# MLP linears of a Mamba-2 + quantized-LoRA MLP kernel: products with rounded values first, those with remainders last, each with its own wait

### What is the reference?

```python
def _qlora_linear(x, q, scale, bias, la, lb):
    w = _dequant(q, scale)
    base = jnp.einsum('btd,od->bto', x, w) + bias
    lora = jnp.einsum('btr,or->bto', jnp.einsum('btd,rd->btr', x, la), lb)
    return base + lora
...
h = x
for blk in range(3):
    i0, i1 = (2 * blk, 2 * blk + 1)
    y = _qlora_linear(h, qweights[i0], scales[i0], biases[i0], lora_a[i0], lora_b[i0])
    y = _layernorm(y, ln_gamma[blk], ln_beta[blk])
    y = jax.nn.gelu(y, approximate=False)
    y = _qlora_linear(y, qweights[i1], scales[i1], biases[i1], lora_a[i1], lora_b[i1])
    h = y + h
```

### What was edited?

In the first linear, the two bias products of a half come first, then for both token tiles all products with `ahi`, then those with `alo`, half kd by half; the single wait for both remainders becomes one for both rounded values, ahead of everything, and one for each remainder. In the second linear, the four products with `ahi` come first and the two with `alo` last, each `kd` with its own wait. The number of products is the same. Each slot has five more wait statements (two became seven).

```diff
                 if half == 0:
-                    pe.wait_ge(h_lo, 2 * n + 2)
-                for b in (2 * half, 2 * half + 1):
-                    to = lin[u][half][:, (b % 2) * DM:(b % 2 + 1) * DM]
-                    nc.tensor.matmul(to, rowsel[:, :], bias3[:, m, :], start=True, stop=False, skip_group_check=True)
-                    passes = [(kd, a, ww) for kd in range(KD) for a, ww in ((ahi, whi), (ahi, wlo), (alo, whi))]
-                    for j, (kd, a, ww) in enumerate(passes):
-                        last = nc.tensor.matmul(to, a[u][:, kd, b * P:(b + 1) * P], ww[:, 2 * m, kd, :],
-                                                start=False, stop=j == len(passes) - 1, skip_group_check=True)
+                    pe.wait_ge(h_hi, 2 * n + 2)
+                for b in pair:
+                    nc.tensor.matmul(to(b), rowsel[:, :], bias3[:, m, :], start=True, stop=False, skip_group_check=True)
+                for b in pair:
+                    for kd in range(KD):
+                        for ww in (whi, wlo):
+                            nc.tensor.matmul(to(b), ahi[u][:, kd, b * P:(b + 1) * P], ww[:, 2 * m, kd, :],
+                                             start=False, stop=False, skip_group_check=True)
+                for kd in range(KD):
+                    if half == 0:
+                        pe.wait_ge(h_lo, 2 * n + kd + 1)
+                    for b in pair:
+                        last = nc.tensor.matmul(to(b), alo[u][:, kd, b * P:(b + 1) * P], whi[:, 2 * m, kd, :],
+                                                start=False, stop=kd == KD - 1, skip_group_check=True)
                 last.then_inc(first_done, 1)
...
-                if o == 0:
-                    pe.wait_ge(g_lo, 2 * n + 2)
-                passes = [(kd, ww, a) for kd in range(KD) for ww, a in ((whi, ahi), (wlo, ahi), (whi, alo))]
+                passes = [(kd, ww, ahi) for kd in range(KD) for ww in (whi, wlo)] + [(kd, whi, alo) for kd in range(KD)]
                 for j, (kd, ww, a) in enumerate(passes):
+                    if o == 0 and ww is whi:
+                        pe.wait_ge(g_hi if a is ahi else g_lo, 2 * n + kd + 1)
                     last = nc.tensor.matmul(lin[u][o][:, :], ww[:, 2 * m + 1, kd, o * P:(o + 1) * P], a[u][:, kd, :],
                                             start=j == 0, stop=j == len(passes) - 1)
                 last.then_inc(second_done, 1)
```

More of the change, by code:

```diff
@@ L1497, in first_linear, with to @@
                 u, m = n % UNITS, block_of(n)
+                pair = (2 * half, 2 * half + 1)
+                def to(b):
+                    return lin[u][half][:, (b % 2) * DM:(b % 2 + 1) * DM]
                 if half == 0:
-                    pe.wait_ge(h_lo, 2 * n + 2)
-                for b in (2 * half, 2 * half + 1):
-                    to = lin[u][half][:, (b % 2) * DM:(b % 2 + 1) * DM]
-                    nc.tensor.matmul(to, rowsel[:, :], bias3[:, m, :], start=True, stop=False, skip_group_check=True)
-                    passes = [(kd, a, ww) for kd in range(KD) for a, ww in ((ahi, whi), (ahi, wlo), (alo, whi))]
-                    for j, (kd, a, ww) in enumerate(passes):
-                        last = nc.tensor.matmul(to, a[u][:, kd, b * P:(b + 1) * P], ww[:, 2 * m, kd, :],
-                                                start=False, stop=j == len(passes) - 1, skip_group_check=True)
+                    pe.wait_ge(h_hi, 2 * n + 2)
[12 more added lines that the diff above has]
+                                                start=False, stop=kd == KD - 1, skip_group_check=True)
                 last.then_inc(first_done, 1)
```

### Where does the old version spend its time?

How to read it: one execution, slowest core, us unless ns; L and a number is a source line. 1 busy time by engine, 2 the same in 40 slices (tenths; PEclk the granted TensorE clock), 3 DMA queues, 4 the chain that set the end, 5 groups by cost and what they waited for, 6 DMA issues and landing times. The chain is left out here.

```text
span 1963.3 us, 36509 instructions
## 1 busy us (share of the span) xinstructions
PE 1815.8 (92%) x12544; PEld 1378.9 (70%) x12544; DVE 1445.5 (74%) x3135; ACT 1309.1 (67%) x2317; POOL 1173.3 (60%) x1032
## 2 busy tenths in 40 slices
PE   5799999999999999999999999999986589899998
PEld 4577777677777777776777777767754478777786
DVE  4687788887877777777777777777743586878755
ACT  3677767777677767677767776777640467676675
POOL 2466666666666654555555555555540487877785
PEclk8899999999999999999999999999986799999999
DMA  4011111111111111111111111110104202121001
GB/s 142 23 38 39 39 37 48 59 37 43 37 37 37 37 39 38 44 58 47 43 37 37 37 37 37 48 59 27 33 12 149 86 1 92 38 76 55 22 22 44
DMA packets 87272, 91.97 MB, mean 47 GB/s; under 512 B 4928, under 2 KB 82448, under 8 KB 87184
## 3 DMA queue, kind: packets, MB, share of 16 engines
q1 hardware_dynamic: 79360, 79.46, 12.5%
q10 hardware_dynamic: 7824, 11.37, 2.4%
HBM read 57.26 MB, written 25.17 MB: 42 GB/s over the span
## 5 line engine op out<-in xcount | busy, mean ns | idle before, releaser
L860 POOL TENSOR_TENSOR L_xc<-L_xpad,L_vec 128x512 f32<-128x512 f32 x160 | 165.9, 1037 | 421.2 <-ACT L_xpad L659 394.0
L381 PE MATMUL L_front<-L_uhi,L_whi 128*128 128x512 f32 x576 | 247.2, 429 | 13.1 <-DVE L_xc L1078 8.4
L530 PE MATMUL L_mix<-L_wo,L_yg 128*128 128x256 f32 x1024 | 238.4, 387 | 3.2 <-POOL L_yg L852 3.2
L381 PE MATMUL L_front<-L_uhi,L_wlo 128*128 128x512 f32 x576 | 229.5, 398 | 0.0
L381 PE MATMUL L_front<-L_ulo,L_whi 128*128 128x512 f32 x576 | 229.5, 398 | 0.0
L1090 DVE TENSOR_TENSOR L_m<-L_dbank,L_gm 128x512 f32<-128x512 f32 x256 | 175.5, 686 | 69.0 <-ACT L_dbank L699 68.6
L530 PEld LDWEIGHTS L_mix<-L_wo,L_yg 128*128 128x128 f32 x1024 | 191.8, 192 | 34.7 <-issue 7.0
L852 POOL TENSOR_TENSOR L_yg<-L_yg,L_sz 128x512 f32<-128x512 f32 x128 | 164.0, 1281 | 86.1 <-DVE L_yg L1105 86.1
L659 ACT ACTIVATE L_xpad<-L_front,L_pbias 128x512 f32<-128x512 f32 x160 | 108.7, 680 | 132.4 <-PE L_front L381 131.6
L697 ACT ACTIVATE L_dbank<-L_dbank 128x512 f32<-128x512 f32 x256 | 148.8, 581 | 45.5 <-PE L_dbank L437 45.4
L487 PE MATMUL L_ybank<-L_m,L_dtx 128*64 128x128 f32 x2048 | 161.3, 284 | 5.5 <-DVE L_m L1090 5.5
(11 more groups left out here) (172 smaller groups left out, 4850.3 us busy)
## 6 DMA issues: line engine op xcount, KB each, us to landing
h<-L_hres SPq DMA_DIRECT2D x32, 512.0 KB, 3.0
L_hin<-in_x SPq DMA_DIRECT2D x16, 512.0 KB, 4.6
L_hres<-in_x SPq DMA_DIRECT2D x16, 512.0 KB, 3.8
L_cc<-L_xc ACTq DMA_DIRECT2D x64, 128.0 KB, 2.3
L_hin<-h SPq DMA_DIRECT2D x16, 512.0 KB, 4.7
L_hres<-h SPq DMA_DIRECT2D x16, 512.0 KB, 3.7
M_hin<-h SPq DMA_DIRECT2D x16, 512.0 KB, 4.7
M_xin<-in_x SPq DMA_DIRECT2D x16, 512.0 KB, 5.7
```

The source lines that it names most:

```text
L381: last = nc.tensor.matmul(to[:, :], ww[:, kd, tile * P:(tile + 1) * P], a[:, kd, :], start=i == 0, stop=i == len(passes) - 1)
L530: last = nc.tensor.matmul(mix[1 - s][:, (b % 2) * DM:(b % 2 + 1) * DM], yg[:, t, b * P:(b + 1) * P], wo[layer][:, t, :], start=t == 0, sto ...
L860: nc.gpsimd.tensor_tensor(xc[p][:, q, :].rearrange("p (b i) -> p b i", b=NB), xpad[:, q, :, 0:P], vector(layer, "conv_w", q * TAPS, 1).uns ...
```

### What were the times without the change?

| what | value |
|---|---|
| time, median of 3 (lowest to highest) | 1965.81 us (1963.12 to 1966.07) |
| the profiled execution: time, span | 1965.04 us, 1963.3 us |
| TensorE, VectorE, ScalarE, GpSimd busy, whole span | 92%, 74%, 67%, 60% |
| the same from 1560 to 1880 us, inside the MLP | 92%, 77%, 70%, 77% |
| granted TensorE clock, mean | 0.97 |
| wait of TensorE in the first linear (L1502) for GpSimd's remainder (L1643), in the MLP | 8.0 us in 3 times |
| mean of one product in the first linear (L1505), `ahi*whi` / `ahi*wlo` / `alo*whi` | 327 / 285 / 285 ns |

### What happened to the run time?

New time over old: 0.9846, so faster.

The kernel after takes 1936.82 us (median of 4 runs, 1931.68 to 1938.85) beside 1965.87 us before: ratio 0.9846, 95% interval 0.9833 to 0.9859, 29 us or 1.5% less. The forecast was 1957 us, with 1950 to 1963.5 as its range.

A forecast was written before the change was run, and what follows sets the result against it. VectorE's slack, 0.85 us per pair of slots around an entering item, was taken as the bound. 7 us from second-linear waits plus 2 us for filling and draining made 9 us: 1957 us, range 1950 to 1963.5.

The forecast's parts named there:

- The direction and the mechanism: Second linear around an entering item: rounded-value products run inside TensorE's 2.34 us remainder wait; output comes 1.15 us sooner.
- The step that failed: Slots around an entering item: VectorE, busy 16.03 of 16.88 us, has 0.85 us of slack per pair and becomes its limit.
- the 7 us that the forecast had summed: Second linear in pairs with entering items: waits of 22.4 us, about nine and a half long ones, give 7 us.
- the forecast's 0.7 to 0.85 us a pair: Two slots around an entering item: the pair gets 0.7 to 0.85 us shorter, limited by VectorE's slack.
- The forecast of 2 us outside the pairs: First linear's remainder waits while the pipeline fills, and the last slots draining in latency: estimated 2 us for both.
- called TensorE full: Slots where no item enters: TensorE busy 9.14 of 9.20 us, so nothing expected but a few hundredths.
- The paired bias products: First linear, slots where no item enters: a few hundredths of a us expected from pairing the bias products.
- The strongest rival: 240 extra waits mid-stream, mostly in TensorE-filled slots, each costing 0.12 us: 14 us added, 1971 us; chance of slower 0.07.

The follow-up runs named there:

- a later comparison: The kernel after, unchanged, run once more on the same chip as later trials: 1933.41 us, ratio 0.9831, 33.2 us under the kernel before of these runs.
- one form: Normalisation of an entering item moved to ScalarE, VectorE taking the shift at the normalisation's old place: 2003.16 us on the kernel before, 1980.89 on the one after.
- the other: Same move to ScalarE, GpSimd taking the shift right behind the reciprocal root: 1972.26 us on the kernel before, 1959.41 on the one after.

### Why was the prediction wrong?

**The direction and the mechanism were right.** The forecast said that the products with rounded values would run while TensorE waited for GpSimd's remainders in the second linear, and that this shortens the loop that spans TensorE, VectorE and GpSimd while an item enters. They do; TensorE's waits there fell from 22.4 to 5.7 us, and the kernel with the second linear alone took 1940.1 us beside 1967.4. With the same order of products behind the old wait it took 1966.2 us, so the gain is the earlier start and nothing in the order itself.

**The step that failed: VectorE's 16.03 busy us of a 16.88 us pair of slots were taken as fixed work, which left 0.85 us to gain.** In a pair like the one that the forecast read, 3.9 us of them were no work. VectorE's normalisation of an entering item, four operations that take 1.37 us when GpSimd does a reciprocal root, took 5.3 us beside GpSimd's subtractions, one ending with each subtraction. When TensorE's part of the loop got shorter, the two engines drifted apart; VectorE's busy time per pair fell to 13.7 us, a steady pair from 16.8 to 15.3 us, and the stretches with entering items gave 20.1 us and not 7. That the collisions lay on the loop was shown by itself: with nothing changed but the place of these four operations in VectorE's list, the old kernel took 1950.4 us, 15.3 us less. The profile before could have told: the chain that ended last ran through them, 5.31 us in such a pair.

**The main cause of the 29 us** is therefore the second linear's early start (27.3 us alone), in two parts. With the collisions already taken away by VectorE's order, it shortened the stretches with entering items by 5.5 us, near the 7 us that the forecast had summed; with them in place, by 18.2 us. The 12.7 us between came by way of the collisions. The 5.5 us are no proof that the forecast's 0.7 to 0.85 us a pair was the right size: VectorE's slack, from which it was worked out, was no limit there, and GpSimd was busy 14.5 of the 14.7 us of a pair. That the two come near each other may be luck.

**The forecast of 2 us outside the pairs was too small as well.** Timing each slot by the start of its first gelu shows 9.2 us there, or 10.2 counted from the start of the pipeline. The first linear alone took 8.3 us off (1959.1 us): 2.5 from the start of the pipeline to the first slot, and 0.22 us in each slot in which a new item follows one that leaves, 9.21 to 8.99 (0.04 of it by the paired bias products, which alone gave 9.17). The forecast had called TensorE full in those slots, 9.14 busy of 9.20 us. It was not: for 0.2 us it waited for a remainder, hidden because a product is drawn 0.40 us long though the next may start after 0.23; the row of the weight load had the wait. Another 3.0 us came in the two slots that follow such a stretch, where the second linear also waited: one slot fell from 8.12 to 7.00 us with the second linear's change alone, and stayed at 8.12 with the first linear's. The first linear's gain and the second's are not independent: alone they sum to 35.6 us, together they gave 29, or 33 in a later comparison.

**The paired bias products** were forecast at a few hundredths of a microsecond a slot: alone they gave 0.03 us a slot, about 1.5 us; the whole kernel took 1964.6 us beside 1967.5.

**The strongest rival, waits that break the stream of products, did not happen.** In the stretch where TensorE never waits, a slot with seven waits took 6.97 us beside 7.01 with two, and the old kernel with the paired bias products alone took 6.97 as well, so the waits neither cost nor gave anything there.

**What limits the kernel where it gained:** GpSimd, nearly. In the kernel after it is busy 29.4 of the 30.6 us of two pairs, some of it waiting for VectorE. With the four operations of the normalisation between VectorE's two residual additions it worked without a gap, 14.65 us a pair beside 14.0 for TensorE's two slots, and the time was 1932.6 us beside 1933.4 for the kernel after, which the runs can't tell apart.

**What stays open:** why the new loop settles into alternating pairs, one with and one without a collision, in most of the stretches, was not tried. Moving the normalisation to ScalarE removed the collisions and still cost about 36 and 44 us in one form, on the kernel before and on the one after, and 7 and 23 us in the other, where ScalarE stood 3 to 5 us for the shift ahead of the gelu; a form without that wait was not tried.

### What carries over to other kernels?

Before an engine's busy time is used as the floor of a loop, compare each group's mean with its shortest instances: where the same operation takes 0.34 us in one place and 1.33 in another, the busy time holds waits, and a shift in phase can give them back or take more. A wait that is released late can often be split, so that the part of the work whose inputs are ready starts at once; here that was worth 1.5%, and in the second linear separate waits for the halves against joint ones gave 5 of 27 us. Look at the row of the weight load, or at distances between starts, before calling TensorE full.

### What did the runs show of the hardware?

- Four fp32 128x256 operations of VectorE with one SBUF tensor and per-partition scalars took 5.31 us beside four GpSimd subtractions of 128x512, and 1.37 us beside a GpSimd reciprocal root of 128x4, which itself took 1.16 us for 1.00. An addition of two SBUF tensors on VectorE (128x1024, 1.21 us) made two subtractions of GpSimd take 3.82 us for 2.5. The Trainium skill ("SBUF — State Buffer", Who interferes with whom) says that VectorE in a 2-port mode, or with two SBUF inputs while GpSimd reads SBUF, contends with GpSimd for a shared pair of ports: whoever issues first has it for the whole instruction and the other is blocked. The trace agrees for the subtractions: each of the four operations ended about 0.15 us behind the subtraction that it had met, and a subtraction that met the long addition took 2.6 us for 1.3. That the four ran in a 2-port mode is not shown by itself. For the root the trace does not agree with "the whole instruction": with the four operations put ahead of the residual additions, three of them started and ended within one root of 1.16 us, which also reads SBUF, at 0.41 us each as elsewhere.
- Waits that are already satisfied, five more in each of 48 slots, cost TensorE nothing that the traces show: 6.97 us a slot with them.
- In each slot, two pairs of bf16 products ahead of 32-bit ones cost 0.03 us less than four single ones.
